# Last two groups of an AdaLN + FFN kernel: projection with two one-pass parts against the ternary weight, mean as a product per tile, second matmul tile by tile

## The diff under test

For groups 6 (chunks 2 to 7) and 7 (all chunks), gelu times `ln_w` is split into a rounded part (ScalarE) and the remainder (VectorE, for group 6's chunks 2 to 4 GpSimd), both of type float32r, and each is multiplied by the plain ternary weight (`xt_in_r`, 256 columns). The weight is kept in DRAM early on and loaded back through `xs`, then copied by GpSimd in step 6. The mean is subtracted by one product per tile: GpSimd sums the gelu chunks of the group, and the sum is multiplied by `wst_mean`, which gets the columns 1 and -1. The second matmul of the last group is issued tile by tile, tiles 0 and 1 between projection products of an earlier group. Tiles 0 and 1 of the last group's projection get two banks of their own and run interleaved.

```diff
+            def high_gelu(n, c):                       # ScalarE
+                act.wait_ge(gelu_done, HC * n + c + 1)
...
+                nc.scalar.activation(high_at(n, c), gelu[:, n % 2, c, :], ACT.Copy, scale=lnw_s[:, c:c + 1])\
+                  .then_inc(high_ready, 1)
...
+            def low_gelu(n, c):                        # VectorE
+                dve.wait_ge(high_ready, split_place(n, c))
...
+                nc.vector.scalar_tensor_tensor(out=low_at(n, c), in0=gelu[:, n % 2, c, :], scalar=lnw_s[:, c:c + 1],
+                                               in1=high_at(n, c).bitcast(F32), op0=ALU.mult, op1=ALU.subtract)\
+                  .then_inc(low_ready, 1)
...
+            def low_gelu(n, c):                        # GpSimd, group 6, chunks 2 to 4
...
+                nc.gpsimd.tensor_scalar(scaled, gelu[:, n % 2, c, :], lnw_s[:, c:c + 1], 0.0, ALU.mult, ALU.add)\
+                  .then_inc(g_scaled, 1)
+                pool.wait_ge(g_scaled, c - 1)
+                nc.gpsimd.tensor_tensor(low_at(n, c), scaled, high_at(n, c).bitcast(F32), ALU.subtract)\
+                  .then_inc(low_ready, 1)
+            def sum_gelu(n, c):                        # GpSimd
...
+                    nc.gpsimd.tensor_tensor(g_sum[n], g_sum[n], gelu[:, n % 2, c, :], ALU.add).then_inc(g_summed, 1)
...
+                if s == GROUPS:                        # GpSimd, first draining step
+                    for c in range(3, HC):
+                        sum_gelu(num(e), c)
+                    keep_x1(d, range(0, 2))
...
+                    for c in range(5, HC):
+                        sum_gelu(num(d), c)
+                    pool.wait_ge(square_done, HC * GROUPS)
+                    nc.gpsimd.tensor_tensor(cv[:, 2, :], cv[:, 2, :], cv[:, 3, :], ALU.add).then_inc(last_squares, 1)
+                    return
...
+                if setup == GROUPS:                    # VectorE, first draining step
+                    residual(d, 0)
+                    ln_tile((0, FINAL - 2), 3)
+                    residual(d, 1)
+                    finish_tile((0, FINAL - 2), 3)
+                    for c in range(5, HC):
+                        low_gelu(num(e), c)
+                    add_squares(e, range(1, HC - 1))
+                    split_z(d)
+                    add_squares(e, range(HC - 1, HC))
...
-            def second(g, u):
+            def second(g, tiles):
...
+                for t in tiles:
...
+                    if n == FINAL:
+                        pe.wait_ge(hq_ready, TT * n + t + 1)
+                    elif t == 0:
+                        pe.wait_ge(hq_ready, TT * (n + 1))
...
+            def project_split(n, t, chunks):           # TensorE
+                pj = proj_bank(n, t)
+                at = slice(t * P, (t + 1) * P)
+                for c in chunks:
...
+                    if c not in SPLIT[n]:
+                        nc.tensor.matmul(pj[:, 0:C + 2], gelu[:, n % 2, c, at], wst[:, c, :], start=(c == 0), stop=False)
                     else:
+                        pe.wait_ge(t3_ready, 1)
+                        pe.wait_ge(high_ready, split_place(n, c))
+                        nc.tensor.matmul(pj[:, 0:C], high_at(n, c)[:, at],
+                                         xt_in_r[:, c, :], start=(c == 0), stop=False)
+                        pe.wait_ge(low_ready, split_place(n, c))
+                        nc.tensor.matmul(pj[:, 0:C], low_at(n, c)[:, at],
+                                         xt_in_r[:, c, :], start=False, stop=False)
+            def project_close(n, t):
...
+                pe.wait_ge(g_summed, split_place(n, HC - 1) - (2 if n == FINAL else 1))
+                if n < FINAL:
+                    nc.tensor.matmul(pj[:, 0:C + 2], g_sum[n][:, at], wst_mean[:, :], start=False, stop=True)
+                else:
+                    nc.tensor.matmul(pj[:, 0:C], g_sum[n][:, at], wst_mean[:, 0:C], start=False, stop=True)
+                    nc.tensor.matmul(pj[:, C:C + 2], g_sum[n][:, at], wst_mean[:, C:C + 2], start=True, stop=True)
...
                     spread_scale(b)                    # TensorE, step of the last hidden layer
+                    fill(7)
+                    second(b, [0])
+                    fill(1)
+                    second(b, [1])
                     fill(TT * HC - place[0])
-                    project(d, 0, range(HC - 1))
+                    second(b, [2, 3])
                     return
                 if setup == GROUPS:
-                    second(d, 0)
-                    second(d, 1)
+                    project_split(num(e), 0, range(0, 5))
                     transpose_x1(d)
-                    project(e, 1, range(HC - 1))
+                    project_split(num(e), 0, range(5, HC))
+                    project_split(num(e), 1, range(0, 1))
                     low_rank(d)
-                    project(e, 0, [HC - 1])
-                    project(e, 1, [HC - 1])
+                    project_split(num(e), 1, range(1, 5))
                     spread_z(d)
-                    place[0] = 2 * HC
-                    fill(3)
+                    project_split(num(e), 1, range(5, HC))
+                    project_close(num(e), 0)
                     fc(d, range(4), False)
-                    fill(4)
+                    project_close(num(e), 1)
                     fc(d, range(4, HC), False)
-                    fill(TT * HC - place[0])
+                    for t in range(2, TT):
+                        project_split(num(e), t, range(HC))
+                        project_close(num(e), t)
                     return
+                if setup == GROUPS + 1:
+                    for c in range(HC):
+                        project_split(num(e), 0, [c])
+                        project_split(num(e), 1, [c])
+                    project_split(num(e), 2, range(HC))
+                    project_split(num(e), 3, range(0, 4))
+                    project_close(num(e), 0)
+                    project_close(num(e), 1)
+                    project_split(num(e), 3, range(4, HC))
+                    project_close(num(e), 2)
+                    project_close(num(e), 3)
+                    return
```

More of the change, by code:

```diff
@@ L72, in sb, with sb_rounded @@
             return ctx.enter_context(nc.sbuf_tensor(name, shape, dt))
+        def sb_rounded(name, shape):
+            with nc.sbuf_tensor(name, shape, F32R) as tensor:
+                return tensor
         def pb(name, shape):
@@ L142, in adaln_ffn_program, with high_at, low_at, split_place @@
         rstd = sb("rstd", [P, TT])
+        SPLIT = {FINAL - 1: range(2, HC), FINAL: range(HC)}
+        proj_kept = nc.dram_tensor("proj_kept", (P, HC * C), F32, kind="Internal").ap()
+        g_sum = {FINAL - 1: xm[:, 0, :], FINAL: xm[:, 1, :]}
+        def high_at(n, c):
+            if n == FINAL:
+                return hid_r[:, c, :]
+            if c < 6:
+                return w1q[:, c // 2 - 1, c % 2 * GT:(c % 2 + 1) * GT]
+            return xq_hi[:, c - 6, :]
+        def low_at(n, c):
+            if n == FINAL:
+                return hq_r[:, c, :] if c < 4 else gelu_r[:, c, :]
+            if c < 4:
+                return y_r[:, c - 2, :]
+            if c < 6:
+                return demod_b_r[:, c - 4, :]
+            return xq_lo[:, c - 6, :]
+        def split_place(n, c):
+            return (len(SPLIT[FINAL - 1]) if n == FINAL else 0) + c - SPLIT[n][0] + 1
         w_int = hq[:, 4:8, :].rearrange("p a b -> p (a b)").bitcast(INT8).rearrange("p (s n) -> p s n", s=2)
@@ L241, in adaln_ffn_program @@
         last_squares = sem("last_squares")
+        proj_stored = sem("proj_stored")
+        ld_t3 = sem("ld_t3")
+        t3_ready = sem("t3_ready")
+        high_ready = sem("high_ready")
+        low_ready = sem("low_ready")
+        g_scaled = sem("g_scaled")
+        g_summed = sem("g_summed")
         proj_psum = sem("proj_psum")
@@ L471, in sum_squares, with keep_x1 @@
                 add_square(g, HC - 1)
-            def keep_x1(g):
+            def low_gelu(n, c):
+                pool.wait_ge(high_ready, split_place(n, c))
+                if c == SPLIT[n][0]:
+                    pool.wait_ge(xqt_psum, 2 * GROUPS)
+                    pool.wait_ge(y_scaled, 2 * GROUPS)
+                    pool.wait_ge(h_psum, HC * GROUPS)
+                scaled = y[:, 2 * c - 4:2 * c - 2, :].rearrange("p t c -> p (t c)") if c < 4 else demod_b[:, c - 4, :]
+                nc.gpsimd.tensor_scalar(scaled, gelu[:, n % 2, c, :], lnw_s[:, c:c + 1], 0.0, ALU.mult, ALU.add)\
[4 more added lines that the diff above has]
+            def sum_gelu(n, c):
+                first = SPLIT[n][0]
+                done = (len(SPLIT[FINAL - 1]) - 1 if n == FINAL else 0) + c - first - 1
+                pool.wait_ge(gelu_done, HC * n + c + 1)
+                if c == first + 1:
+                    pool.wait_ge(y_psum, 2 * GROUPS)
```

(175 more changed lines are left out.)

76 lines of the change are left out of this document (48 added, 28 removed).

## The program it belongs to

```python
# first block, its end: h is the 1024-wide hidden layer
x = x + bit_linear(silu(conv(...)), w2)     # int8-like activations times ternary w2
# second block; absmean(W) is ternary: -1, 0 or 1
h = gelu(einsum('btd,hd->bth', cond(x), absmean(W_fc)))
h = layernorm(h, ln_w, ln_b)                # over the 1024 hidden values
x = x + einsum('bth,dh->btd', h, absmean(W_proj))
```

## Baseline

| what | value |
| --- | --- |
| time, median of 3 | 390.57 us (389.96 to 392.13) |
| profiled execution's own time, and its span | 390.62 us, 388.8 us |
| TensorE busy (PE) | 352.0 us, 91% |
| weight loads (PEld), overlapping | 293.8 us, 76% |
| VectorE (DVE), ScalarE (ACT), GpSimd (POOL) busy | 307.0, 278.8, 177.3 us |
| projection products (L1400), 512 records | 124.0 us busy |
| addition of squares, VectorE (L976) at 351.02 | 3.02 us for three, 128x512 |
| addition of squares, GpSimd (L459) | 1282 ns each, 128x512 |

### Profiler output for the unedited kernel

How to read it: one execution, slowest core, us unless ns; L and a number is a source line. 1 busy time by engine, 2 the same in 40 slices (tenths; PEclk the granted TensorE clock), 3 DMA queues, 4 the chain that set the end, 5 groups by cost and what they waited for, 6 DMA issues and landing times. The chain is left out here.

```text
span 388.8 us, 5759 instructions
## 1 busy us (share of the span) xinstructions
PE 352.0 (91%) x1922; PEld 293.8 (76%) x1922; DVE 307.0 (79%) x600; ACT 278.8 (72%) x387; POOL 177.3 (46%) x190
## 2 busy tenths in 40 slices
PE   3869959997789899989999899989998999998995
PEld 2748948775567788778887788778887888787885
DVE  1797797998868987898889897989798985984442
ACT  1636993996799569965997589867995799672800
POOL 2134469416579216930595049612941196013131
PEclk9988987999699999999999999999999999999999
DMA  6984029200000003000300020000000010010011
GB/s 214 403 349 181 0 67 339 82 2 0 2 2 1 0 2 108 2 1 2 109 2 0 0 76 35 2 1 25 30 1 2 0 56 1 0 56 0 2 54 54
DMA packets 13564, 21.97 MB, mean 57 GB/s; under 512 B 1760, under 2 KB 10592, under 8 KB 12768
## 3 DMA queue, kind: packets, MB, share of 16 engines
q1 hardware_dynamic: 12960, 21.42, 15.7%
q10 hardware_dynamic: 576, 0.20, 0.3%
HBM read 17.42 MB, written 4.19 MB: 56 GB/s over the span
## 5 line engine op out<-in xcount | busy, mean ns | idle before, releaser
L1400 PE MATMUL pbank<-wst,gelu 128*128 128x258 f32 x512 | 124.0, 384 | 0.1
L1400 PEld LDWEIGHTS pbank<-wst,gelu 128*128 128x128 f32 x512 | 93.0, 190 | 11.9 <-issue 0.2
L438 POOL TENSOR_TENSOR rstd<-ln_stat,minus_half 128x1 f32<-128x1 f32 x32 | 17.9, 561 | 137.7 <-DVE ln_stat L991 137.7
L559 ACT ACTIVATE hid<-cv 128x512 f32<-128x512 f32 x64 | 71.2, 1170 | 0.9 <-DVE cv L898 0.5
L890 DVE SCALAR_TENSOR_TENSOR cv<-hbank,convw_s,cv 128x504 f32<-128x504 f32 x64 | 47.2, 740 | 18.1 <-ACT cv L552 17.6
L552 ACT ACTIVATE cv<-hbank,convb_s,convw_s 128x512 f32<-128x512 f32 x64 | 48.7, 777 | 10.4 <-PE hbank L1280 7.9
L635 ACT ACTIVATE hq<-hq_int 128x1024 bf16<-128x1024 int8 x32 | 36.2, 1132 | 24.4 <-DVE hq_int L937 24.4
L459 POOL TENSOR_TENSOR square_sum<-square_sum,square 128x512 f32<-128x512 f32 x36 | 46.2, 1282 | 2.9 <-POOL square_sum L459 0.4
L1280 PE MATMUL hbank<-xq_hi,w1q 128*128 128x512 f32 x128 | 44.5, 431 | 3.0 <-DVE xq_lo L882 1.7
L898 DVE SCALAR_TENSOR_TENSOR cv<-hbank,convw_s,cv 128x504 f32<-128x504 f32 x64 | 46.7, 733 | 0.0
L1280 PE MATMUL hbank<-xq_lo,w1q 128*128 128x512 f32 x128 | 42.3, 413 | 0.0
(11 more groups left out here) (161 smaller groups left out, 595.9 us busy)
## 6 DMA issues: line engine op xcount, KB each, us to landing
xt_in<-in_x_t SPq DMA_DIRECT2D x8, 512.0 KB, 7.6
xs<-in_x SPq DMA_DIRECT2D x8, 512.0 KB, 8.0
out<-xs SPq DMA_DIRECT2D x7, 512.0 KB, 2.9
xs<-in_dec_w SPq DMA_DIRECT2D x1, 2816.0 KB, 15.0
hid<-in_w_t SPq DMA_DIRECT2D x1, 1024.0 KB, 9.0
xs<-in_dec_w SPq DMA_DIRECT2D x1, 1024.0 KB, 4.9
gelu<-in_w_t SPq DMA_DIRECT2D x1, 1024.0 KB, 7.0
gelu<-in_fc_t SPq DMA_DIRECT2D x1, 1024.0 KB, 8.7
```

Of the source, the lines that this page charges most:

```text
L559: nc.scalar.activation(hid[:, :, c], cv[:, c % 4, :], ACT.Silu).then_inc(silu_done, 1)
L1400: nc.tensor.matmul(pj[:, 0:C + 2], gelu[:, p, c, t * P:(t + 1) * P], wst[:, c, :], start=(c == 0), stop=(c == HC - 1))
```

## On the chip

Run time went up by 2.0%.

| | before | after |
| --- | --- | --- |
| time, median | 391.35 us (4 runs, 389.96 to 392.17) | 400.78 us (4 runs, 395.85 to 400.94) |
| ratio, 95% interval | | 1.0202 (1.0153 to 1.0251) |
| profiled execution's own time, and its span | 390.62 us, 388.8 us | 400.94 us, 399.1 us |
| PE, DVE busy | 352.0, 307.0 us | 356.3, 327.2 us |
| ACT, POOL busy | 278.8, 177.3 us | 287.0, 204.9 us |

A forecast was written before the change was run, and what follows sets the result against it. TensorE was taken as the bound in the draining steps: 8.0 us from cheaper products plus the 1.1 us gap, about 9 us, less some 2.5 us of waits, net 6.5 us, so 384.1 us, likely 381.5 to 388.0.

The forecast's parts named there:

- TensorE is the bound in the draining steps: Last two steps: TensorE works almost without a gap from 351.16 us, so work taken off it shortens the program.
- A pair of one-pass products costs 0.23 us instead of 0.45: Groups 6 and 7, four tiles each: 0.85 and 1.15 us saved a tile after added costs, 8.0 us in all.
- A low part takes VectorE about 0.7 us and an addition GpSimd 1.3 to 1.5 us: Draining steps: at these durations TensorE waits some 2.5 us for low parts, squares and sums.
- The strongest way to the other side: GpSimd's serial work runs slow beside busy VectorE; TensorE loses 11 us instead of 2.5: about 392.6 us; chance of slower 0.06.
- The second matmul tile by tile closes a gap of 1.1 us: Last group's second matmul: earlier tiles close TensorE's 1.1 us gap before the transposes.
- The copy and the DRAM round trip cost nothing: GpSimd's copy of the weight and its trip through DRAM fall where nothing waits for them.

## Afterwards

### Why the prediction was wrong

The main cause of the slower time: GpSimd's new additions of gelu read two operands from SBUF at the same time as VectorE's low parts (what is left of gelu times `ln_w` beside ScalarE's rounded high parts) and additions of squares do, and each makes the other wait. VectorE's operations on 128x512 took 1.33 to 1.76 us instead of 0.7 to 0.75, GpSimd's additions 1.5 to 1.7 instead of 1.28, and TensorE, which had been the bound, waited 7.2 us for VectorE. With the additions replaced by fills that keep GpSimd as busy but read nothing, VectorE was back at 0.7 to 0.75 us, the part from the last reduction of the hidden layer to the end fell from 64.8 to 54.3 us, and the kernel took 389.2 us instead of 400.8 (before: 391.4).

Point by point:

- *TensorE is the bound in the draining steps (the two at the end, which only empty the pipeline), so what is taken off it shortens the program.* True of the kernel before, whose TensorE has hardly a gap from 351 to 385 us. It stopped being true with the change, with which TensorE waits for VectorE.
- *A pair of one-pass products costs 0.23 us instead of 0.45.* Measured: 0.115 us from start to start of each product at full clock, and a tile of group 6 went from 3.71 to 2.9 us. The saving on TensorE was there.
- *A low part takes VectorE about 0.7 us and an addition GpSimd 1.3 to 1.5 us, with about 2.5 us of waits in all.* This step failed: the waits, put at 2.5 us, became a loss of 10.5 us by the collisions. The prices were taken one engine at a time, and the change puts both to work on SBUF at once for some 20 us. The trace of the kernel before had warnings. GpSimd's last addition took 1.54 us where others take 1.28, and an addition of VectorE overlapped its start. And three additions of squares on VectorE took 2.28 us with GpSimd idle, but 3.02 us beside GpSimd's additions for the residual:

```profile
346.59 2.28 DVE L976 TENSOR_TENSOR square_sum<-square_sum,square 128x512 f32<-128x512 f32 x3
349.46 3.23 POOL L479 TENSOR_TENSOR xs<-x,lnb_proj 128x256 f32<-128x256 f32 x4 [4.09 <-DVE x L953]
351.02 3.02 DVE L976 TENSOR_TENSOR square_sum<-square_sum,square 128x512 f32<-128x512 f32 x3
```

- *The strongest way to the other side: GpSimd at the slow end of its rows beside a busy VectorE, 392.6 us.* The right pair of engines, but it charged GpSimd alone and at 1.5 us. VectorE lost more, up to 1.0 us in each operation, and is the one TensorE waits for.
- *Not in the prediction: TensorE's clock.* Where TensorE waited, the granted clock fell to 1.2 GHz (0.50 from 355 to 360 us). With spare products in the waits it stayed at 2.4 GHz and the part from the last reduction to the end shrank by 2.4 us (396.8 us in all). All of that lay ahead of the last group's gelu; behind it that part took 31.7 us at either clock.
- *The second matmul tile by tile closes a gap of 1.1 us.* Right: put into the kernel before, with only VectorE's additions of squares moved along, it gave a ratio of 0.9965 (0.9941 to 0.9989), 1.4 us.
- *The copy and the DRAM round trip cost nothing.* The profiles agree within their scatter: the last reduction of the hidden layer starts at 333.49 us before, and at 332.2 to 334.4 us in the kernels with them. No run left them out alone.

In the part from the last reduction on, 48.8 us were forecast (55.3 less 6.5). Of the 16 us that are missing, 10.5 are the collisions, with the loss of clock that they bring. Cutting GpSimd's sums to 8 of 512 columns instead gave 53.6 us (387.9 us, ratio 0.9912), so GpSimd's queue is some 1 us on top, within what the timing can tell. The remaining 5 us (53.6 less 48.8) are read from the traces and were not tried one by one. GpSimd's low parts collide with VectorE's small operations on the scale of the hidden layer, and the quantisation starts 6.3 us after the start of the last reduction instead of 5.2. The squares are late: in the kernel with the sums cut TensorE still waits 1.0 us for those of group 6, and 0.9 us for those of the last group, ahead of which ScalarE makes its high parts, 5.2 us, and VectorE its eight low parts. Behind that last wait the clock falls to half once more in that kernel, for some 3.4 us, of which about half is lost, by an estimate from the two clocks. The closing products of a tile of group 7 cost 1.1 us where 0.95 was reckoned. From the last group's gelu to the end the change takes 27.1 to 27.3 us even without collisions, and the kernel before 27.3 us: what TensorE saves there, the longer chain on ScalarE and VectorE, those waits and the clock take back. How the 5 us divide among these stays open.

The Trainium skill has the rule, in "SBUF — State Buffer", section "Who interferes with whom": a VectorE instruction with two SBUF inputs contends with a GpSimd instruction that reads SBUF, and not with one that only writes it. The traces agree in both halves: VectorE's operations on 128x512 took 1.33 to 1.76 us beside the additions and 0.7 to 0.75 us beside the fills. The same section of the Trainium skill says that ScalarE never waits on anyone; four high parts took 2.60 us with an addition of GpSimd beside them and 2.60 us with fills.

### What to carry to other kernels

Before giving GpSimd elementwise work to relieve another engine, look at what VectorE does in the same microseconds: if VectorE reads two operands from SBUF while GpSimd reads from it, price the work on both engines at the durations of operations that overlap in the trace, not at those of operations alone. A saving on the bounding engine is worth no more than the next chain behind it allows, so sum up that chain (here high part, low part, squares, closing product) with the same care. And a bounding engine that begins to wait may lose its clock too, which charges the waits again.

### What the runs showed of the hardware

The length of VectorE's operation hardly matters for the collision. An operation on 128x4 that took 0.16 us before the change took 1.12 us (from 338.78 us on) beside one of GpSimd's subtractions, and the reciprocal ahead of it, with one operand, kept its 0.18 us. Another (from 338.10 us on) took 0.43 us instead of 0.16 beside a scaling by GpSimd, which reads only one tile. The kernel after:

```profile
337.84 0.69 POOL L540 TENSOR_SCALAR y<-gelu,lnw_s 128x512 f32<-128x512 f32 x1
338.10 0.43 DVE L1057 TENSOR_TENSOR h_stat<-h_stat,floor 128x4 f32<-128x4 f32 x1
338.57 0.18 DVE L1059 RECIPROCAL h_stat<-h_stat 128x4 f32<-128x4 f32 x1
338.61 1.27 POOL L543 TENSOR_TENSOR y_r<-y,w1q 128x512 fp32r<-128x512 f32 x1
338.78 1.12 DVE L1061 TENSOR_TENSOR h_stat<-h_stat,levels 128x4 f32<-128x4 f32 x1
339.94 0.18 DVE L1063 RECIPROCAL h_stat<-h_stat 128x4 f32<-128x4 f32 x1
```

The small operation ends just as GpSimd's does (339.90 and 339.88 us, and both at 338.53 us): it waits for the end of the other, it is not merely slowed.
